# One iteration of a pipelined four-layer kernel: attention's TensorE products each placed one product earlier

## The diff under test

Attention's four products, and the steps that feed them.

On TensorE each of `queries` (transposes of the normalised input), `scores`, `weights_transposed` (transposes of the probabilities) and `readout` moves ahead of the FFN product that stood before it; `readout` moves ahead of the first three steps of the down product. On ScalarE the copy of the transposed queries moves ahead of the exponentials of the recurrence, the second mask's high half and the first two hidden halves. On VectorE the maximum of the scores' rows moves ahead of `inner(2)`. No operation is added or taken away, and no semaphore wait changes; what changes is the order.

```diff
@@ ScalarE, run() @@
                 if ffn:
                     tanh(1)
+                if att and ffn:
+                    queries()
                 if wkv:
                     wkv_exps(i + 1)
                 if last and ffn:
...
                     high(0)
                 if first:
                     prep_hi(7)
-                if att and ffn:
-                    queries()
                 if ffn:
                     high(1)
@@ VectorE, run() @@
-                if ffn and not first:
-                    inner(2)
                 if att:
                     s, g = S["att_dve"], i - 1
                     dve.wait_ge(S["att_pe"], after("att_pe", "scores", g))
                     nc.vector.tensor_reduce(nmax, mix_p[:, 0:GB * T].rearrange("p (b t) -> p b t", b=GB),
                                             AX.X, ALU.max, negate=True).then_inc(s, 1)
+                    if ffn:
+                        inner(2)
                     if wkv:
                         wkv_inverse(0, i + 1)
@@ TensorE, run() @@
                     to_channels(tp_a, n1).then_inc(S["wkv_pe"], 1)
+                if att:
+                    queries()
                 inner_product(1, 1)
                 if first:
                     prep(7)
                     pe.wait_ge(prep_lo, 6)
+                inner_product(0, 2)
+                if first:
+                    pe.wait_ge(prep_lo, PREP)
                 if att:
-                    queries()
-                inner_product(0, 2)
-                if first:
-                    pe.wait_ge(prep_lo, PREP)
+                    scores()
                 inner_product(1, 2)
                 if first:
                     transform_down(0)
                     transform_down(1)
-                if att:
-                    scores()
                 inner_product(0, 3)
-                inner_product(1, 3)
                 if att:
                     weights_transposed()
+                inner_product(1, 3)
...
                 else:
-                    down(0, DOWN_STEPS[:3])
                     if att:
                         readout()
-                    down(0, DOWN_STEPS[3:])
+                    down(0, DOWN_STEPS)
                     down(1, DOWN_STEPS).then_inc(S["ffn_pe"], 1)
```

## The program it belongs to

```python
x = x + tanh(g_xattn[0]) * wkv(layernorm(x), ctx)             # recurrence over the tokens
x = x + tanh(g_ffn[0])   * gated_ffn(layernorm(x))            # Hadamard transforms, 256 -> 1024 -> 256, silu
x = x + tanh(g_xattn[1]) * masked_attention(layernorm(x), ctx)  # keys = values = ctx, 128 of them
x = x + tanh(g_ffn[1])   * experts(layernorm(x))              # 8 experts of rank 64, the best one only

def masked_attention(h, m):
    scores = where(mask, einsum('bsd,bmd->bsm', h, m) * 256 ** -0.5, -1e30)
    return einsum('bsm,bmd->bsd', softmax(scores), m)
```

## The kernel as it stood

| what | value |
|---|---|
| median of 3 runs | 299.18 us (298.96 to 302.72) |
| profiled execution, its own time | 299.34 us |
| its span | 297.6 us |
| PE busy | 257.1 us (86%) |
| PE weight loads busy (PEld) | 199.3 us (67%) |
| DVE busy | 218.2 us (73%) |
| ACT busy | 153.3 us (52%) |
| POOL busy | 140.1 us (47%) |
| mean granted TensorE clock | 0.975 of full speed |

### Its profile

The page is one execution under the profiler, slowest core; times in us unless marked ns, Lnnn a source line. Parts: engine busy times, 40 slices in busy tenths (PEclk is TensorE's granted clock), DMA queues, the critical chain, the costliest instruction groups (busy, mean ns, idle before and its releaser), DMA issues.

```text
span 297.6 us, 6086 instructions
## 1 busy us (share of the span) xinstructions
PE 257.1 (86%) x2024; PEld 199.3 (67%) x2024; DVE 218.2 (73%) x542; ACT 153.3 (52%) x345; POOL 140.1 (47%) x136
## 2 busy tenths in 40 slices
PE   0798868768596899999999999999999999998764
PEld 0344644357475688868777878887788778886542
DVE  3978988358587689788978897889789887455541
ACT  3362825336942495259426843774476357525340
POOL 1387961443576149415931692278137713430303
PEclk9999999799979799999999999999999999999799
DMA  7999000000000000010000000000000000000000
GB/s 218 413 420 397 18 0 1 0 2 0 0 3 1 2 0 0 2 37 0 0 0 35 0 0 0 35 0 0 7 28 0 0 35 2 0 2 35 2 35 35
DMA packets 3344, 13.14 MB, mean 44 GB/s; under 512 B 633, under 2 KB 1017, under 8 KB 2562
## 3 DMA queue, kind: packets, MB, share of 16 engines
q1 hardware_dynamic: 3330, 12.96, 11.2%
HBM read 10.87 MB, written 2.10 MB: 44 GB/s over the span
## 4 chain that ended last, share of the span: by engine, by line
issue 27%; POOL 23%; PE 21%; DVE 14%; ACT 10%; DMA 2%; POOLq 1%; SPq 0%; ACTq 0%; DVEq 0%
POOL h_h L404 7%; PE gate_p L1109 5%; POOL rstd L336 4%; PE down_p L1204 3%; PE up_p L1109 3%; POOL y_t L363 3%; DMA raw_gate<-w_gate_t 2%; ACT n L490 2%; POOL hm_h L424 2%; DVE rden L756 2%; POOL ev L350 2%; POOL num L356 2%; ACT e L501 2%; ACT tanh_g L585 1%; DVE st L710 1%
## 5 line engine op out<-in xcount | busy, mean ns | idle before, releaser
L490 ACT ACTIVATE n<-x_all,shift,rstd 128x256 f32 (+1 forms) x64 | 34.9, 593 | 56.4 <-DVE shift L733 43.2
L336 POOL TENSOR_TENSOR rstd<-var,neg_half 128x2 f32<-128x2 f32 x32 | 22.4, 701 | 78.9 <-DVE var L721 70.7
L1109 PE MATMUL up_p<-n2h,up_h 128*128 128x256 f16 x384 | 47.3, 273 | 4.0 <-DVE up_h L801 4.0
L1109 PE MATMUL gate_p<-n2h,gate_h 128*128 128x256 f16 x384 | 48.4, 277 | 1.5 <-DVE n2h L928 1.4
L1204 PE MATMUL down_p<-down_h,h_h 128*128 128x256 f16 x384 | 47.0, 275 | 3.0 <-DVE down_h L882 2.7
L404 POOL TENSOR_TENSOR h_h<-h_f,h_h 128x512 f16<-128x512 f32 x32 | 36.9, 1157 | 18.0 <-ACT h_h L574 17.9
L1204 PEld LDWEIGHTS down_p<-down_h,h_h 128*128 128x128 f16 x384 | 36.7, 98 | 12.8 <-DVE down_h L882 3.2
L1109 PEld LDWEIGHTS up_p<-n2h,up_h 128*128 128x128 f16 x384 | 37.0, 98 | 10.1 <-DVE up_h L801 4.6
L1109 PEld LDWEIGHTS gate_p<-n2h,gate_h 128*128 128x128 f16 x384 | 37.1, 99 | 8.8 <-issue 2.1
L585 ACT ACTIVATE tanh_g<-gate_p,small 128x256 f32<-128x256 f32 x64 | 26.8, 472 | 9.2 <-PE gate_p L1109 9.1
L913 DVE SCALAR_TENSOR_TENSOR z_g<-tanh_g,gate_p 128x512 f32<-128x512 f32 x32 | 21.7, 679 | 12.1 <-ACT tanh_g L585 12.1
(11 more groups left out here) (193 smaller groups left out, 413.8 us busy)
## 6 DMA issues: line engine op xcount, KB each, us to landing
c_all<-ctx_tok SPq DMA_DIRECT2D x1, 2048.0 KB, 23.1
out_tok<-x_all SPq DMA_DIRECT2D x8, 256.0 KB, 2.0
x_all<-x_tok SPq DMA_DIRECT2D x1, 1792.0 KB, 14.1
v_all<-ctx_chan SPq DMA_DIRECT2D x1, 1792.0 KB, 17.7
raw_gate<-w_gate_t SPq DMA_DIRECT2D x1, 1024.0 KB, 7.3
raw_up<-w_up_t SPq DMA_DIRECT2D x1, 1024.0 KB, 9.5
raw_down<-w_down_t SPq DMA_DIRECT2D x1, 1024.0 KB, 11.2
a_w<-a_t SPq DMA_DIRECT2D x1, 512.0 KB
```

The costliest lines, as they stand in the source:

```text
L336: nc.gpsimd.tensor_tensor(rstd[k][:, :], var[k][:, :], neg_half[:, :], ALU.pow)\
L490: nc.scalar.activation(dst[:, b, :], src(b), ACT.Identity, bias=shift[k][:, b:b + 1], scale=rstd[k][:, b:b + 1])\
L1109: o = nc.tensor.matmul(dst, lhs(a), rhs(b), start=first and n == 0, stop=last and n == 2)
```

## Expected

TensorE was taken to set the loop's pace, busy 28.43 us of 29, VectorE close behind at 24.68. From 299.2 us, plus 2.8 for the loop and iteration 7, minus 1.3 for iteration 1: 300.7 us, range 297.6 to 303.4.

## Timing with the edit

The kernel now needs 1.1% more time.

| what | before | changed |
|---|---|---|
| median of 25 runs each, same chip | 300.89 us (298.39 to 303.89) | 303.27 us (300.82 to 307.5) |
| ratio, 95% interval | | 1.0107 (1.0075 to 1.0139) |
| mean of all 25 runs | 300.96 us | 303.36 us |
| profiled execution, its own time | 299.34 us | 301.79 us |
| its span | 297.6 us | 300.0 us |

The changed kernel is slower by about 1%, inside the 2% that count as the same. The ratio compares runs within 1.5% of each kernel's fastest, which leaves out 7 of the 25 runs before and 1 of the 25 changed ones; the means of all runs stand 2.4 us, or 0.8%, apart.

What follows compares the result with a forecast made beforehand.

Steps and rivals of the forecast that it cites:

- order alone could only add or remove waits: Loop, TensorE and VectorE: the change takes no work from either, so it can only remove or add waits; it adds one.
- The stall: TensorE ahead of the queries' transposes, waiting for normalised input and the second mask's bank: about 0.7 us, iterations 2 to 6.
- the gaps around the down product: Old down product waits about half a microsecond for the last hidden halves, readout waits too; part of the stall falls there.
- the term for the loop: Iterations 2 to 6: TensorE's stall delays up product, hidden value and VectorE's list; net loss 0.5 us for each of five.
- The gain of iteration 1: TensorE's 3.43 us stand for the queries' copy goes; GpSimd's 1.99 us wait less some 0.7 comes back: about 1.3 us.
- The 0.3 us given to iteration 7: Iteration 7, after the loop: a net loss of 0.3 us added to the loop's, about 2.8 us together.
- The sum: Whole kernel: 299.2 + 2.8 - 1.3 = 300.7 us.
- the strongest way to a clearly slower kernel: Stall finds no gap, late VectorE list holds up probabilities: 1.2 us in each of six iterations, 305.5 us; slower given 0.08.

## Review

### Why the direction was right and the size was not

The main cause of the slowdown is that two things, a stall of TensorE ahead of the queries' transposes and the early copy of the queries on ScalarE, delay the recurrence's scans on VectorE by 0.69 us in every loop iteration. The loop's period rose from 28.68 to 29.29 us, an increase that comes five times, against a gain of 1.36 us in iteration 1. With the stall removed, the copy put back and all else as changed, the period was 28.58.

- **That order alone could only add or remove waits was right.** The busy sums of TensorE are 257.1 and 256.5 us, those of VectorE 218.2 and 217.7, and the loop lengthened all the same. TensorE goes by its list: the next up product, which in the kernel before started at 164.87, straight behind the recurrence's transposes, stood behind the blocked queries until 165.93. The Trainium skill, "PSUM — Partial Sum Buffer", section "Engine vs sequencer instructions", says that matmuls start and complete in program order; the trace agrees, with that start at 165.93 where, by the kernel before, 164.8 would have done (an estimate: the transposes ahead start at 164.32 and took 0.44 us there).
- **The stall was forecast at 0.7 us in each loop iteration, and it is 0.68**: the transposes ahead start at 164.32 and take 0.44 us, the queries start at 165.44, when VectorE has read the second mask out of the bank that they overwrite. (The 0.52 us of idle time in TensorE's list counts from the modelled end of those transposes.) Its cost was forecast at 0.5 us an iteration after what the gaps around the down product swallow. With the stall alone left in, the copy being put back behind the exponentials, the period grew by 0.49 us. That agreement is in part luck. The gaps swallowed next to nothing: with only the queries moved the scan came 0.69 us late and the period grew by 0.68, and in the changed kernel TensorE stands 0.40 us at the down product for the third hidden half, a wait that the kernel before did not have. What lowered the cost was another thing: the up product came 1.17 us later, counted from the first `z_g`, but the hidden value behind it only 0.60, and the moves of the other products gave back 0.09.
- **The step that failed is the term for the loop, sized at 5 x 0.5 us from TensorE's stall alone.** It measured 5 x 0.60. The forecast followed the stall through TensorE to VectorE and never asked what the other half of the same move does on ScalarE. There the copy of the transposed queries stands ahead of the recurrence's exponentials, and VectorE's scan waits for those. With the stall removed and the copy left early, the period still grew by 0.34 us: 0.49 and 0.34 alone, 0.61 together. The two do not add up, since the scan goes by the later of two steps, the hidden value ahead of it on VectorE's list and the exponentials that it reads; in the changed kernel they end 0.03 us apart. Together they cost more than the stall alone, because the copy itself waits for the stalled transposes: the exponentials end 4.62 us behind the first `z_g` with the early copy alone and 4.87 with the stall as well.
- **The gain of iteration 1 was right in way and size.** The 3.43 us that TensorE stood ahead of the scores came down to a gain of 1.36 us (forecast 1.3), because ScalarE still converts the experts' weights there and TensorE then waits 2.55 us for the probabilities. What came back is what was forecast: GpSimd's first hidden half starts 0.68 us later than before, counted from the start of the iteration, and its wait of 1.99 us ahead of the third is gone, so that one starts 1.34 us earlier.
- **The 0.3 us given to iteration 7 measured 0.12**: there, without the recurrence's transposes and norm, TensorE's idle time ahead of the queries is 0.23 us, where its list shows 0.52 in the loop.
- **The sum.** Forecast +1.5 us; the rows give 5 x 0.60 + 0.12 - 1.36 = +1.8, all runs +2.0 to +2.4, the ratio of 1.0107 about +3.2. So the terms of the forecast miss the rows by only 0.3 us. Between runs of like granted clock the two kernels stand 1.9 to 2.1 us apart, so most of what the ratio has beyond the rows lies in which runs it compares. The last 0.1 to 0.3 us between the rows and the runs is not settled.
- **What the strongest way to a clearly slower kernel feared, that the late list also holds up the probabilities at 1.2 us in each of six iterations, did not come**: in the changed kernel TensorE does not wait for them in the loop, where the row maximum now comes ahead of the third hidden value. Its 305.5 us does not follow from its terms either: 299.2 + 7.2 is 306.4, and 305.1 with the gain of 1.3 taken off.

### What to carry to other kernels

Where a product is moved forward on one engine, its feeding steps move on the others; follow each engine's list from its own row, because an early copy delays what it overtakes just as a stall does. When a step waits for two others that end almost together, removing one delay alone shows only part of the cost: here removing the stall gave back 0.27 us of 0.61 and moving the copy back 0.12, while both gave back 0.71. Ask of a product moved forward both when its operands are there and what frees its output bank: here the operands came at 165.29 and the bank, which VectorE was reading for another stage, at 165.38.

### What the runs showed of the hardware

Stretches at TensorE's low clock land differently from run to run, also where nothing was changed. The end of iteration 0, by VectorE from the recurrence's residual add to the next low half, took 67.18 - 58.72 = 8.46 us before, 68.20 - 58.69 = 9.51 changed and 66.44 - 57.97 = 8.47 in the second trace of the changed kernel. The busy times by stretch, before and then changed (the third number from the end is the granted clock):

```profile
59.00:67.00 8.00, 4.83 (x42) 3.83 (x40) 4.25 (x14) 3.17 (x9) 4.02 (x5) 1.00 0.01 2
```

```profile
59.00:68.00 9.00, 6.03 (x41) 4.51 (x40) 4.22 (x14) 3.09 (x9) 3.96 (x5) 0.81 0.01 2
```

The clock was at its high level (2.4 GHz) all through that stretch before, and part of it at the low one (1.2 GHz) in the changed trace, after TensorE had stood 2.58 us and, some 5 us later, 2.51 us for halves of the down weights in both. After the first stand the clock was low for a while in both traces, after the second only in the changed one. The Trainium skill, "TensorE: Matmul & The Clock Gate", Part 1, says that the clock has these two levels and follows how busy the engine has been; here the same waits gave 0.81 over the stretch in one run and 1.00 in another. One such stretch is worth about 1 us, a third to a half of the whole effect of this change: a difference of this size has to be read from periods at the high clock, or between runs of like granted clock.
